# The first sixteen and last thirteen steps of a pipelined audio layer in an order of their own

**Profile.** How to read it: one execution, slowest core, us unless ns; L and a number is a source line. 1 busy time by engine, 2 the same in 40 slices (tenths; PEclk the granted TensorE clock), 3 DMA queues, 4 the chain that set the end, 5 groups by cost and what they waited for, 6 DMA issues and landing times.

```text
span 1137.2 us, 19013 instructions
## 1 busy us (share of the span) xinstructions
PE 1041.6 (92%) x6408; PEld 756.7 (67%) x6408; DVE 1031.3 (91%) x1978; ACT 969.8 (85%) x1479; POOL 540.1 (47%) x276
## 2 busy tenths in 40 slices
PE   5989999999999999999999999999999999996554
PEld 3656677667767776777766766777677766774443
DVE  2537999999999999999999999999999999999974
ACT  3388998999999998999999999999999899987532
POOL 0113455545554564546455554555455554554341
PEclk9799999999999999999999999999999999987777
DMA  2100010110201110110111101020111011110111
GB/s 45 51 6 27 18 60 20 34 59 23 68 22 61 35 55 24 32 63 19 59 35 60 35 28 51 28 67 18 61 34 61 21 33 35 35 34 18 34 35 51
DMA packets 49260, 44.17 MB, mean 39 GB/s; under 512 B 3465, under 2 KB 49164, under 8 KB 49164
## 3 DMA queue, kind: packets, MB, share of 16 engines
q1 hardware_dynamic: 49164, 42.95, 12.0%
HBM read 12.27 MB, written 30.67 MB: 38 GB/s over the span
## 4 chain that ended last, share of the span: by engine, by line
PE 56%; ACT 28%; issue 10%; DVE 4%; DMA 1%; POOL 0%; SPq 0%; ACTq 0%; POOLq 0%; DVEq 0%
PE work L446 14%; PE work L435 11%; PE hbank L411 8%; PE hbank L380 7%; PE work L460 5%; PE work L457 4%; ACT centred L604 4%; ACT L586 3%; ACT out_sb L623 3%; ACT quant_t L611 3%; ACT resid L556 2%; ACT ga L596 2%; PE hbank L404 2%; ACT ga L579 2%; ACT L596 2%
## 5 line engine op out<-in xcount | busy, mean ns | idle before, releaser
L1025 POOL TENSOR_TENSOR rstd<-var_eps,minus_half 117x4 f32<-117x4 f32 x64 | 121.5, 1899 | 340.4 <-DVE var_eps L853 340.4
L446 PE MATMUL work<-normed,gate_w 128*128 128x468 f32 x512 | 248.4, 590 | 19.3 <-ACT gx L579 12.7
L435 PE MATMUL work<-frames_t,w_centred 128*128 128x468 f32 x512 | 234.9, 582 | 1.0 <-ACT frames_t L546 0.7
L1031 POOL TENSOR_TENSOR scaled<-centred,factor 117x1024 f32<-117x1024 f32 x64 | 173.2, 2706 | 84.3 <-DVE factor L883 84.3
L1018 POOL TENSOR_TENSOR ratio<-cum 128x936 f32<-128x936 f32 x64 | 150.6, 2353 | 70.0 <-DVE cum L801 70.0
L457 PEld LDWEIGHTS work<-w_mean,frames_t 128*117 128x117 f32 x1024 | 138.3, 184 | 62.8 <-issue 61.5
L411 PE MATMUL hbank<-f_hi,quant_t 128*117 128x256 f32 x512 | 146.4, 319 | 14.7 <-ACT quant_t L611 14.1
L460 PE MATMUL work<-inv_d_col,squares 128*117 128x1 f32 x1024 | 142.1, 243 | 0.0
L623 ACT ACTIVATE out_sb<-hbank,mean_out 117x256 f32<-117x256 f32 x256 | 109.4, 491 | 37.8 <-PE hbank L411 37.8
L411 PE MATMUL hbank<-f_lo,quant_t 128*117 128x256 f32 x512 | 136.1, 299 | 0.0
L411 PEld LDWEIGHTS hbank<-f_hi,quant_t 128*117 128x117 f32 x512 | 100.9, 197 | 51.3 <-ACT quant_t L611 51.3
(11 more groups left out here) (116 smaller groups left out, 2214.1 us busy)
## 6 DMA issues: line engine op xcount, KB each, us to landing
out_dram<-out_sb SPq DMA_DIRECT2D x64, 468.0 KB
raw<-x_dram SPq DMA_DIRECT2D x15, 708.0 KB
raw<-x_dram SPq DMA_DIRECT2D x4, 177.0 KB
ratio<-L_tok_W_dram SPq DMA_DIRECT2D x1, 256.0 KB, 2.8
rec<-L_ffn_weight_dram SPq DMA_DIRECT2D x1, 256.0 KB
gate_w<-L_attn_ig_w_dram SPq DMA_DIRECT2D x8, 4.0 KB, 1.9
gate_w<-L_attn_ag_w_dram SPq DMA_DIRECT2D x8, 4.0 KB, 1.7
ident<-ident_dram SPq DMA_DIRECT2D x1, 64.0 KB, 2.2
```

The costliest lines, as they stand in the source:

```text
L435: last = mm(o[:, 0:UNIT], w_centred[:, k, m * P:(m + 1) * P], frames_t[:, q % 2, :, 2 * k:2 * k + UNIT // 2], start=(k == 0), stop=(k == 1))
L446: mm(o[:, 0:UNIT], gate_w[:, g, k, :], normed[:, row.parity, k, u * UNIT:(u + 1) * UNIT], start=True, stop=True).then_inc(signal, 1)
L1025: g.tensor_tensor(rstd2[:, :], var_eps[:, :], minus_half[0:TILE, :], ALU.pow).then_inc(rstd2_done, 1)
L1031: g.tensor_tensor(scaled.rearrange("p t (b c) -> p (t b) c", c=BW), centred.rearrange("p t (b c) -> p (t b) c", c=BW), factor[:, :].unsque ...
```

**Starting point.**

| | before |
|---|---|
| median of 3 runs | 1138.39 us (1136.17 to 1140.35) |
| the profiled execution's own time | 1138.95 us |
| its span | 1137.2 us |
| TensorE (PE) busy | 1041.6 us, 92% |
| VectorE (DVE) busy | 1031.3 us, 91% |
| ScalarE (ACT) busy | 969.8 us, 85% |
| GpSimd (POOL) busy | 540.1 us, 47% |
| mean granted clock of TensorE | 0.965 of full |

**Task.**

```python
def reference(x, W, b, a_param, ig_w, ig_b, ag_w, ag_b, weight, bias, delta_w, delta_act):
    frames = x[:, idx] * hanning(256)             # 16 x 1872 x 256, hop 64
    h = einsum('bnf,fh->bnh', frames, W) + b
    y = layernorm(h)
    gate_x = sigmoid(block_linear(y, ig_w, ig_b)) # 8 blocks of 32
    gate_a = sigmoid(block_linear(y, ag_w, ag_b))
    log_a = -8.0 * gate_a * softplus(a_param)
    mult = sqrt(maximum(1.0 - exp(2.0 * log_a), 1e-7))
    p = maximum(shifted_cumprod(exp(log_a)), 1e-7)
    h = h + p * cumsum(y * gate_x * mult / p)
    x_q = mxfp4_pseudo_quant(layernorm(h), delta_act)   # blocks of 32
    w_q = mxfp4_pseudo_quant(weight, delta_w)
    return h + einsum('bsd,od->bso', x_q, w_q) + bias
```

**Modification.** Steps 0 to 15 and 66 to 78 are replaced, on every engine, by a written-out list. The loop over steps 16 to 65 has the body of before. The order of bank use at both ends is tabled too, and a bank is looked up by row and unit. `block_pow` waits for the product before it.

```diff
+OPEN, CLOSE = 16, 66
 RING = [
-    ("proj0", 2, 2, 0), ("quant", 1, 4, 1), ("proj1", 2, 2, 2), ("audio", 3, 2, 0), ("rstd", 1, 2, 1),
...
+    [
+        ("proj0", 6), ("quant", 15), ("proj1", 6), ("audio", 5), ("rstd", 7), ("gate0", 8), ("gate1", 8),
+    ],
...
+OPENING_FILLS = [
+    ("audio", 0, 1), ("proj0", 0), ("proj1", 0), ("proj0", 1), ("proj1", 1), ("audio", 2), ("rstd", 0),
...
+CLOSING_FILLS = [
+    ("gate2", 56), ("proj0", 60), ("quant", 51), ("proj1", 60), ("audio", 61), ("gate0", 57), ("gate1", 58),
...
+def fills():
+    order = [(what, n) for what, *units in OPENING_FILLS for n in units]
+    for s in range(OPEN, CLOSE):
+        order += [(what, s - lag) for what, lag in RING[s % UNITS]]
+    order += [(what, n) for what, *units in CLOSING_FILLS for n in units]
+    return {fill: (i % ROTATING, i // ROTATING + 1) for i, fill in enumerate(order)}
...
-        def steps(body):
-            for i in range(LAST + 1):
-                body(Row(i))
+        def steps(opening, body, closing):
+            opening()
+            for s in range(OPEN, CLOSE):
+                body(s)
+            closing()
+        def on(task, n, *parts):
+            row, u = Row(n // UNITS), n % UNITS
+            if not parts:
+                task(row, u)
+            for part in parts:
+                task(row, u, *(part if isinstance(part, tuple) else (part,)))
...
         @block.tensor
-                    if step.v * UNITS + q == FIRST + 2:
-                        turn_ffn_weights()
+            def opening():
+                turn_ffn_weights()
+                on(audio, 0); on(audio, 1); on(project, 0, 0, 1); on(stats, 0, 0); on(project, 1, 0)
+                on(stats, 0, 1, 2, 3); on(project, 1, 1); on(audio, 2); on(spread_rstd, 0); on(stats, 1, 0)
...
+            def closing():
...
+                on(turn_h2, 58, 0, 1); on(bias, 58, 0); on(turn_quant, 57); on(gate, 63, 2)
+                on(feed_forward, 57, 0, 1); on(bias, 58, 1); on(turn_h2, 59, 0, 1); on(turn_quant, 58)
+                on(feed_forward, 58, 0, 1); on(bias, 59, 0); on(turn_h2, 60, 0, 1); on(bias, 59, 1)
+                on(turn_quant, 59); on(feed_forward, 59, 0, 1); on(bias, 60, 0); on(turn_h2, 61, 0, 1)
...
         @block.vector
             def block_pow(row, q):
                 dve.wait_ge(amax_y_done, row.v * UNITS + q + 1)
+                wait(dve, quant_done, row.v * UNITS + q)
...
-                    if step.v * UNITS + q == FIRST + 1:
-                        ffn_scales()
-                        ffn_rounded()
-                    elif step.v * UNITS + q == FIRST + 2:
-                        ffn_bias()
-                    elif step.v * UNITS + q == FIRST + 3:
-                        ffn_halves()
+            def opening():
+                ffn_scales()
+                ffn_rounded()
+                ffn_bias()
+                ffn_halves()
+                on(take_stats, 0); on(normalise, 0); on(take_stats, 1); on(normalise, 1); on(take_stats, 2)
...
+            def closing():
...
+                on(stats2, 59, 0, 1, 2, 3); on(stats2_joined, 59); on(round_bits, 58); on(round_magic, 58)
+                on(running_sum, 63, 1); on(round_add, 58); on(block_pow, 58); on(round_subtract, 58)
+                on(mean_and_var, 59); on(round_product, 58); on(gated, 63); on(block_max, 59); on(block_max_y, 59)
+                on(recurrence, 60, 1); on(block_inverse, 59); on(recurrence, 61, 0); on(block_pow, 59)
...
+                on(round_subtract, 61); on(round_product, 61); on(stats2, 62, 0, 1); on(recurrence, 63, 0)
+                on(stats2, 62, 2, 3); on(stats2_joined, 62); on(mean_and_var, 62); on(recurrence, 63, 1)
```

More of the change, by code:

```diff
@@ L63 @@
 TINY = 1e-28
-def behind(q, lag):
-    return -((q - lag) // 4), (q - lag) % 4
+OPEN, CLOSE = 16, 66
 RING = [
-    ("proj0", 2, 2, 0), ("quant", 1, 4, 1), ("proj1", 2, 2, 2), ("audio", 3, 2, 0), ("rstd", 1, 2, 1),
[6 rows of a table removed]
-    ("proj0", 1, 1, 0), ("quant", 0, 3, 1), ("proj1", 1, 1, 2), ("audio", 2, 1, 0), ("rstd", 0, 1, 1),
-    ("gate1", 3, 2, 2), ("gate0", 3, 2, 0), ("gate2", 3, 2, 1), ("gate3", 2, 2, 2),
+    [
+        ("proj0", 6), ("quant", 15), ("proj1", 6), ("audio", 5), ("rstd", 7), ("gate0", 8), ("gate1", 8),
+    ],
+    [
+        ("gate3", 9), ("proj0", 6), ("quant", 15), ("proj1", 6), ("audio", 5), ("rstd", 7), ("gate2", 8),
+        ("gate1", 8), ("gate3", 8),
+    ],
+    [
+        ("gate2", 10), ("proj0", 6), ("quant", 15), ("proj1", 6), ("audio", 5), ("rstd", 7), ("gate0", 9),
+        ("gate1", 8), ("gate2", 8), ("gate0", 8), ("gate3", 7),
+    ],
+    [
+        ("proj0", 6), ("quant", 15), ("proj1", 6), ("audio", 5), ("rstd", 7), ("gate1", 8), ("gate0", 8),
+        ("gate2", 8), ("gate3", 9),
+    ],
+]
+OPENING_FILLS = [
[10 rows of a table added]
+    ("audio", 10),
+]
+CLOSING_FILLS = [
[7 rows of a table added]
+    ("quant", 58, 59, 60, 61, 62, 63),
 ]
@@ L93, in back, with bank_of @@
         return Row(self.v - n)
[L96 to L101, removed]
-def bank_use(row, what, n):
[L106 to L113, removed]
+def fills():
[4 more added lines that the diff above has]
+    return {fill: (i % ROTATING, i // ROTATING + 1) for i, fill in enumerate(order)}
+FILLS = fills()
+def bank_of(row, what, n):
+    return FILLS[what, row.v * UNITS + n][0]
+def bank_use(row, what, n):
+    return FILLS[what, row.v * UNITS + n][1]
 def program(nc, x, tok_w, tok_b, a_param, ig_w, ig_b, ag_w, ag_b, ffn_w, ffn_b, delta_w, delta_act,
@@ L259, in program, with spot @@
         N_CONSTS = 7
-        FIRST = 7
-        LAST = BATCH + 4 - 1
-        def steps(body):
-            for i in range(LAST + 1):
-                body(Row(i))
[L268 to L274, removed]
+        def steps(opening, body, closing):
[9 more added lines that the diff above has]
+                task(row, u, *(part if isinstance(part, tuple) else (part,)))
+        def spot(s):
             def at(lag, task, *which):
-                place = unit(step, q, lag)
-                if place:
-                    task(*place, *which)
+                n = s - lag
+                if 0 <= n < BATCH * UNITS:
+                    task(Row(n // UNITS), n % UNITS, *which)
             return at
@@ L287, in wait_taken @@
         def wait_taken(eng, row, what, n):
-            wait(eng, taken[bank_of(what, n)], bank_use(row, what, n))
+            wait(eng, taken[bank_of(row, what, n)], bank_use(row, what, n))
         def wait_full(eng, row, what, n):
-            wait(eng, full[bank_of(what, n)], bank_use(row, what, n))
+            wait(eng, full[bank_of(row, what, n)], bank_use(row, what, n))
         @block.sync
@@ L331, in store, with body @@
                 sp.dma_start(rows, out_sb[:, u % 2, :, :]).then_inc(stored[u % 2], 16)
[L333 to L340, removed]
+            def opening():
+                on(load, 0); on(load, 4); on(load, 8); on(load, 12); on(store, 0)
+            def body(s):
+                q, at = s % UNITS, spot(s)
+                if q == 0:
+                    at(0, load)
+                at(15, store)
+            def closing():
+                on(store, 51); on(store, 52); on(store, 53); on(store, 54); on(store, 55); on(store, 56)
+                on(store, 57); on(store, 58); on(store, 59); on(store, 60); on(store, 61); on(store, 62)
+                on(store, 63)
+            steps(opening, body, closing)
             for parity in range(2):
@@ L363, in fill @@
             def fill(row, what, n):
-                bank = bank_of(what, n)
+                bank = bank_of(row, what, n)
                 wait(pe, taken[bank], bank_use(row, what, n) - 1)
@@ new lines, in body @@
+            def body(s):
+                q, at = s % UNITS, spot(s)
+                if q == 1:
+                    at(9, gate, 3)
+                at(7, stats, 1)
+                if q == 2:
+                    at(10, gate, 2)
+                at(6, project, 0)
+                for part in range(2, 4):
+                    at(7, stats, part)
+                at(15, turn_quant)
+                at(6, project, 1)
+                for part in range(2):
+                    at(15, feed_forward, part)
+                at(5, audio)
+                at(13, turn_h2, 0)
+                at(7, spread_rstd)
+                at(13, turn_h2, 1)
+                if q == 2:
+                    at(9, gate, 0)
+                at(6, stats, 0)
+                if q == 0:
+                    at(8, gate, 0)
+                elif q == 1:
+                    at(8, gate, 2)
+                elif q == 2:
+                    at(8, gate, 1)
+                at(14, bias, 0)
+                if q == 0:
+                    at(8, gate, 1)
+                elif q == 3:
+                    at(8, gate, 1)
+                    at(8, gate, 0)
+                at(14, bias, 1)
+                if q == 1:
+                    at(8, gate, 1)
+                    at(8, gate, 3)
+                elif q == 2:
```

(197 more changed lines are left out.)

299 lines of the change are left out of this document (121 added, 178 removed), and 21 rows, old and new, of tables (CLOSING_FILLS, OPENING_FILLS, RING).

**Predicted.** With TensorE and VectorE nearly full in an unchanged steady middle, the two ends were taken to decide the time: 1138.4 + 18 (opening) - 8 (closing) = 1148 us, range 1137 to 1160 us.

**After the run.** New time over old: 1.0269, so slower.

| | before | after |
|---|---|---|
| median | 1138.39 us (5 runs, 1136.17 to 1141.17) | 1171.76 us (5 runs, 1168.52 to 1191.0) |
| ratio, without the two long executions of after | | 1.0269, 95% interval 1.0238 to 1.03 |
| the profiled execution's own time, span | 1138.95, 1137.2 us | 1186.75, 1185.0 us |

The change costs 33.4 us by the medians. The profiled execution of after is one of two long ones (1186.75 and 1191.0 us, mean granted clock 0.944 and 0.941; the other three, 1168.52 to 1171.76 us, had 0.953 to 0.960), so its parts add up to 47.8 us and not to 33.4.

A forecast was written before the change was run, and what follows sets the result against it.

The forecast's parts named there:

- The late start: Opening: TensorE, waiting for the feed-forward weights, begins on audio at about 35.8 us instead of 11.06 us, 24.7 us later.
- the better order wins 6.5 us of idle back, so the opening costs 18 us: Opening, TensorE: of at most 9.2 us of idle the new order wins back 6.5 us, leaving a cost of 18 us.
- the closing wins 8 of VectorE's 15 us of idle: Closing: scans kept back fill VectorE's gaps, winning 8 us of the 15.1 us idle before its last product.
- each of the last units: Closing: VectorE idles 4.20 us for each of these, where the next h2 transpose stands behind the feed-forward.
- The range's upper end, 1160 us: Whole kernel: the slow end of the predicted range, 1137 to 1160 us.
- The wait in block_pow costs nothing: The wait added in block_pow is on work long done, so it costs nothing.

**Why the prediction failed on size, though not on direction.**

**The main cause.** The change costs 33.4 us by the medians because both written-out lists keep engines waiting. TensorE's list begins with the transposes of the feed-forward weights, which are the last constants to be loaded and need VectorE's rounding first: its first audio transpose moved from 11.06 to 36.62 us, and in the profiled execution units 3 to 51 all run 25.3 to 25.4 us late (a unit is timed by the start of the reduce that takes its block maxima). With this opening alone, the closing as before, the kernel took 1170.5 us against 1139.8 of before. ScalarE's list of the closing puts other work between the outputs of units 54 and 55, which free the banks that the next h2 transposes need: in a kernel with the new closing alone, keeping these outputs together took the time from 1159.6 to 1143.5 us, against 1140.0 us of before. A part of the closing's loss, some 13 of 22.5 us in the profiled execution, goes with a lower granted clock of TensorE, whose cause is open.

**The late start was forecast rightly.** The prediction read from two rows, the issue of the weights' load and the last product of their rounding, that TensorE would start on audio 24.7 us later; measured 25.6 us. With the new opening alone, loading these weights first took the time from 1170.5 to 1149.0 us.

**The step "the better order wins 6.5 us of idle back, so the opening costs 18 us" failed.** None came back, and the opening cost 25.3 us. From the first audio transpose to unit 3 TensorE had the same 738 or 739 matmuls and took 148.8 us before and 148.5 us after. Its idle did shrink, from 9.4 to 6.8 us, but its busy time grew from 139.4 to 141.7 us at a granted clock of 0.92 instead of 0.94. In a trace of the new opening alone it took 154.0 us at 0.88. With the weights prepared where they were and the closing as before, the new order of the opening gave no gain at all (1145.0 us against 1140.0). TensorE was busy 94% of this stretch, and the 2.6 us of idle that the new order took away lie within the scatter of its clock.

**The step "the closing wins 8 of VectorE's 15 us of idle" failed, with the wrong sign.** It was 22.5 us slower in the profiled execution, 19.9 us by the medians of the new closing alone. The gain that was foreseen did exist, at the place foreseen: unit 63 came 27.7 us behind unit 61 before (1089.8 to 1117.5 us) and 22.4 us behind it in after (1140.7 to 1163.1 us). VectorE had the same work in both (19.3 and 19.0 us), and its waits for the h2 transposes fell from 7.3 to 0.4 us. But the idle was read from the tail of before alone, and read too evenly: the 4.20 us that the prediction gave to "each of the last units" stood once, the units ahead had 2.15 and 0.67 us. The stretch from unit 55 to 57, in which VectorE had been busy throughout, was taken to stay full. The windows of before and of after for it (length, then TensorE, its loads, VectorE, ScalarE, GpSimd, clock, DMA share, GB/s):

```profile
999.50:1033.20 33.70, 26.46 (x150) 19.38 (x148) 33.58 (x62) 28.63 (x43) 16.14 (x10) 0.85 0.09 29
```

```profile
1036.20:1078.10 41.90, 32.70 (x167) 23.19 (x166) 33.07 (x61) 29.95 (x44) 17.52 (x9) 0.79 0.07 23
```

VectorE worked 33.6 of 33.7 us before and 33.1 of 41.9 after. So the term counted the idle that the new list could fill and not the idle that it could make.

It also left out the clock. From unit 52 to 53 the profiled execution of after took 22.5 us at a clock of 0.66. In the kernel with the weights prepared where they were and the same closing it took 15.3 us at full clock. The two windows, after first:

```profile
979.20:1001.70 22.50, 20.40 (x83) 13.83 (x82) 14.96 (x32) 13.47 (x21) 8.32 (x6) 0.66 0.07 22
```

```profile
954.50:969.80 15.30, 13.20 (x87) 9.47 (x86) 14.94 (x31) 12.84 (x21) 6.70 (x6) 1.00 0.10 32
```

From unit 57 to 60 after took 52.3 us at 0.66, and the new closing alone 46.3 us at 0.76. So of the 22.5 us some 8 lie where the outputs are split and some 13 go with a clock that was lower than in other executions of the same order.

**The range's upper end, 1160 us, failed with both terms.** It allowed the closing to win nothing, not to lose.

**"The wait in block_pow costs nothing" held:** the steady middle, which has this added wait on VectorE in every step, took 775.20 us in both.

**What stays open.** The two ends alone cost 30.7 and 19.9 us, and the whole change 33.4, all by the medians. The profiled execution shows about the sum (47.8 us); the three shorter ones, which set the median, have no trace. Their clock says where the difference goes: span times mean clock is 1114.5 to 1120.0 us in all five executions of after, and the rest, span times the missing share of the clock, is 46.7 to 55.0 us in the three shorter and 66.4 and 70.2 us in the two long ones. In which stretches the shorter ones kept the clock, and why the clock falls in some executions and not in others, is not known. Nor is the clock's share told from the waits' in the 8.4 us of the stretch from unit 55 to 57.

In the split outputs of unit 55, in the new closing alone, part of what stood between the halves was a table load of 1.28 us on ScalarE. The Trainium skill ("ScalarE: Activation LUTs", What ACT_TABLE_LOAD costs) gives about 1283 ns for the load and about 1380 ns more for a drain. The first figure agrees with this trace; of the second no gap is seen in it: the load ran from 1036.16 to 1037.44 us, the activation ahead of it ended at 1036.14 and the next began at 1037.45. The load cost 1.3 us and not 2.7.

**What to carry to other kernels.**

When the lists of instructions of engines that take them in order are rewritten, read the first entry of each list for what it waits for, down to the place of the load in the queue: one set-up task at the head delays everything by its own latest input, and here the full middle gave none of it back (25.3 us at unit 3, 25.4 us at unit 51). Where a bank is reused, put the instructions that free it ahead of work that nobody waits for; in the list they look like any others, and those of two units held back were worth 8 us in one stretch and 16 us by the medians. Splitting them is not bad in itself: the steady loop splits them too, with only a square between, and so does the new closing for units 52, 53 and 56, which the edit left as they were. Judge a new order at an end of a pipeline by stages cut at one instruction of each unit, since a gain in the last stages (5 us here) can hide a loss a few units earlier.

**What the runs showed of the hardware.**

TensorE's granted clock drops to its lower level, 1.2 GHz, without the engine having stopped for long. In the kernel before it had been busy 16.99 of 19.3 us, with no wait above 0.94 us, when the clock fell at about 30 us, and it was busy without a break while the clock stayed low. Four projection matmuls took 1.82 us ahead of the fall and 3.47 us behind it:

```profile
11.00:30.30 19.30, 16.99 (x83) 11.30 (x84) 3.74 (x15) 6.35 (x11) 1.02 (x1) 0.99 0.18 47
30.30:44.30 14.00, 14.00 (x47) 9.59 (x46) 9.12 (x23) 4.51 (x7) 1.01 (x1) 0.52 0.14 47
```

```profile
24.18 1.82 PE L435 MATMUL work<-frames_t,w_centred 128*128 128x468 f32 x4
...
34.33 3.47 PE L435 MATMUL work<-frames_t,w_centred 128*128 128x468 f32 x4
```

In after such a stretch came late in the opening; TensorE had been busy 29.41 of the 30 us ahead of it, and was busy 24.09 of the 25 us around it:

```profile
130.00:155.00 25.00, 24.09 (x84) 13.85 (x83) 18.26 (x36) 12.49 (x20) 13.28 (x7) 0.66 0.00 0
```

That stretch is also where the earlier start of unit 0 in the new order (14.8 us late, where TensorE had begun 25.6 us late) was lost again by unit 2 (25.6 us late). In the middle, with TensorE busy 755.6 of 775.2 us, it came in none of the eight traces. The Trainium skill ("TensorE: Matmul & The Clock Gate", Part 1) says that "the default state is throttled, and activity releases the throttle"; here the clock fell while TensorE was active, and the measurement stands. What sets it off was not isolated.
